# Decay factors and diagonals written by ScalarE, tables cast by GpSimd, the first block transposed tile by tile, and a layernorm scale applied behind the projections

## The chip, the cores and the metric

The kernel runs on one core of one Trainium2 chip, as one program in which every engine has its own instruction stream: PE (TensorE), DVE (VectorE), ACT (ScalarE), POOL (GpSimd) and SP (SyncE, which here only starts DMAs). The metric is device time in microseconds, the median of three runs; lower is better.

## The reference, cut to what matters

Two layers over x of shape (64, 64, 256), that is 4096 tokens of 256 channels:

```python
x = x + wkv(w, u, layernorm(x), ctx)      # scan over the 64 tokens of a sequence:
#   y = (A*p + E*v) / (A*q + E), with E = exp(u + k), then p, q decay by exp(w) and take in exp(k)
x = x + ffn(layernorm(x), router_w, gate_w, up_w, down_w)
# ffn: logits = n @ router_w.T; expert = best of 8; weight = softmax(top-2 logits)[0]
#   out = ((silu(n @ gate_w[e].T) * (n @ up_w[e].T)) @ down_w[e].T) * weight
def layernorm(x): return (x - mean(x)) / sqrt(var(x) + 1e-5)
```

## The kernel before, in words

The work has three stages; every wait is written out by hand with semaphores, and each engine's order is the order of the code.

**Blocks.** 8 blocks of 512 tokens go through a software pipeline (`run_blocks`, one `step` function per engine, step s working on blocks s, s-1, ... s-4). For a block DVE takes the mean and variance of its rows (`stats1`, L901 and L905), ACT makes 1/sqrt (L545, L552), DVE a shift (`shift1`, L912), ACT normalises three of the four 128-row tiles (L560) and POOL the fourth (L432). PE transposes the tiles into PSUM (`to_channels`, L729), ACT takes exponentials (L506, L511), DVE scans along the tokens (`scan`, L921: `sk` sums exp(k), `sv` sums exp(k)v), POOL multiplies (`weigh`, L400), adds (`denominator`, L422) and adds the residual (`residual`, L412). PE adds the numerator up in PSUM with a diagonal matrix of exp(u) as weights (`read_out`, L717, L718), DVE multiplies by the inverse denominator (`divide`, L931), PE makes router logits (`logits`, L687) and rows (`rows`, L707), which go to a table of rows in HBM. The scan reads its decay factors from two PSUM banks that DVE fills once (`setup_decay`, L867 and L868); DVE also fills the diagonals (`setup_router`, L883) and three small bf16 tables (`setup_tables`, L874 to L876), all ahead of the second block's statistics. `first_best` (L965 to L970) finds each token's expert; it runs in four pieces: 16 tiles of 128 tokens in the middle of step 7, between the two halves of `divide`, then 8, 4 and 4 tiles behind the last block.

**Routing.** From the experts found, two matmuls and a chain of DVE instructions make a list that sorts the 4096 tokens by expert into 39 tiles of 128 rows.

**Tiles.** POOL gathers the rows of a tile by indirect DMA (L467). DVE takes mean and variance (`moments` L1091, `join` L1098), and `normalise3` writes the normalised tile `ng` (L1141: subtract the mean, multiply by 1/sqrt) and `z`, the scaled difference of the two best logits (L1144). PE transposes `ng` (L783), ACT copies it (L623), PE runs the gate and up projections (L807), ACT the silu (L630) and a tanh of `z` (L632), DVE the product (`hidden`, L1152), PE transposes it (L818), ACT copies (L646), PE runs the down projection (L827), DVE scales and adds the residual (`finish`, L1167), POOL scatters (L473). For tiles 0 to 2, ACT makes 1/sqrt (`first_rstd`, L637, L640), and then loads the table with Silu (L660); for later groups DVE makes it with 11 small instructions on up to four tiles at once: `with_eps`, `root_seed` and three rounds of `root_square`, `root_times`, `root_better` (L1105 to L1128). PE's step n is: transpose tile n+2, gate and up of n+1, transpose the product of n, down of n-1. DVE's order is written out for the first tiles and a rule (`step3`) for tiles from 7 on.

## Time and profile before

| | us |
|---|---|
| median of three runs | 215.67 (215.56 to 215.81) |
| the profiled execution: time | 215.06 |
| its span in the profile | 213.0 |
| busy in the span: PE, DVE, ACT, POOL | 171.2, 170.3, 109.4, 139.1 |
| granted PE clock, mean | 0.92 of full speed |

The profiled execution is 0.61 us faster than the median, and 2.06 us of its time lie outside its span. The busy shares are averages over three stages with different limits, so the rows below are taken by stage: the blocks up to about 87 us, the routing up to 101.6 us, the tiles up to 208.4 us.

### The profile page before, as it was taken

The page shows a single profiled execution, that of the slowest core. Times are in us where ns is not written, and L with a number is a line of the kernel's source. Part 1 is how long each engine was busy: PE and PEld are TensorE (multiplying, and loading weights), DVE is VectorE, ACT ScalarE, POOL GpSimd, SP SyncE. Part 2 cuts the span into 40 slices and gives each one's busy share as a digit, 9 for nine tenths or more (in the row PEclk, how much of TensorE's full clock was granted, in tenths as well). Part 3 has the DMA queues.
Part 4 walks back from the last instruction along what each step waited for, and adds up shares of the span by engine and source line. Part 5 has one row for each costly group of instructions (what it writes and reads, how often), then busy time and mean ns, then how long its engine had stood idle before and what let it go on. Part 6 is the DMA issues. An engine that isn't in the chain of part 4 may idle for free.

```text
span 213.0 us, 3791 instructions
## 1 busy us (share of the span) xinstructions
PE 171.2 (80%) x824; PEld 120.5 (57%) x825; DVE 170.3 (80%) x618; ACT 109.4 (51%) x296; POOL 139.1 (65%) x141
## 2 busy tenths in 40 slices
PE   0329689499986989622499889999999999999991
PEld 0224366358645467521256557777777777777770
DVE  2999998899999886794689899987978786867431
ACT  3578794998997643420353323444344344434430
POOL 1196994998997972004777777777777777443335
PEclk9999999669999699655569999999999999999999
DMA  6678446876839979591344333323333244211110
GB/s 179 190 267 294 139 158 202 251 240 206 298 92 334 280 203 269 157 283 34 102 108 113 110 102 100 100 86 103 98 102 101 80 98 119 77 38 49 51 41 0
DMA packets 20731, 31.16 MB, mean 146 GB/s; under 512 B 2558, under 2 KB 14342, under 8 KB 20712
## 3 DMA queue, kind: packets, MB, share of 16 engines
q1 hardware_dynamic: 16520, 21.24, 31.7%
q0 software_dynamic: 3744, 9.47, 15.6%
q10 hardware_dynamic: 448, 0.23, 0.4%
q8 instruction: 7, 0.11, 0.2%
q14 instruction: 12, 0.10, 0.2%
HBM read 22.41 MB, written 9.44 MB: 150 GB/s over the span
## 4 chain that ended last, share of the span: by engine, by line
PE 52%; DVE 31%; issue 7%; ACT 5%; DMA 3%; POOL 1%; SPq 1%; DVEq 0%; ACTq 0%; POOLq 0%
PE bank L807 18%; PE bank L827 14%; DVE sv L921 5%; PE bank L717 4%; PE bank L718 4%; PE bank L818 3%; DVE six L901 3%; PE bank L783 3%; DVE sk L921 3%; PE bank L687 2%; DVE six L1091 2%; DVE ng L1141 2%; DMA shared<-x 1%; DMA shared<-x_rows,get_id 1%; ACT shared L560 1%
## 5 line engine op out<-in xcount | busy, mean ns | idle before, releaser
L467 POOL DMA_INDIRECT shared<-x_rows,get_id x39 | 37.8, 969 | 27.3 <-DVE get_id L1071 15.7
L807 PE MATMUL bank<-wgu,ngt 128*128 x156 | 55.4, 479 | 0.0
L473 POOL DMA_INDIRECT out<-ob,put_id x39 | 39.3, 1008 | 24.0 <-DVE ob L1167 16.4
L827 PE MATMUL bank<-wdn,hht 88*128 x156 | 40.1, 380 | 0.0
L807 PEld LDWEIGHTS bank<-wgu,ngt 128*128 128x128 f32 x156 | 27.6, 197 | 9.8 <-issue 1.9
L630 ACT ACTIVATE sg<-bank 128x176 f32<-128x176 f32 x39 | 12.4, 317 | 33.1 <-PE bank L807 33.0
L827 PEld LDWEIGHTS bank<-wdn,hht 88*128 88x128 f32 x156 | 26.5, 190 | 2.3
L623 ACT ACTIVATE ngt<-bank 128x256 f32<-128x256 f32 x39 | 15.0, 384 | 24.8 <-PE bank L783 24.1
L1152 DVE TENSOR_TENSOR hh<-bank,sg 128x176 f32<-128x176 f32 x39 | 13.2, 339 | 17.1 <-ACT sg L630 17.0
L729 PE MATMUL bank<-kc,shared 128*128 128x128 f32 x64 | 11.6, 333 | 17.9 <-ACT shared L560 15.5
L783 PE MATMUL bank<-kc,ng 128*128 128x128 f32 x78 | 16.0, 287 | 9.1 <-DVE ng L1141 9.0
L400 POOL TENSOR_TENSOR ev<-shared 128x512 f32<-128x512 f32 x16 | 20.0, 1273 | 3.4 <-ACT shared L506 3.4
L717 PE MATMUL bank<-ev,diag 128*128 128x512 f32 x32 | 19.2, 687 | 3.2 <-DVE sv L921 2.9
L412 POOL TENSOR_TENSOR x2t<-yt,shared 128x512 f32<-128x512 f32 x14 | 17.7, 1278 | 6.1 <-DVE yt L931 5.9
L729 PEld LDWEIGHTS bank<-kc,shared 128*128 128x128 f32 x64 | 9.0, 171 | 19.8 <-issue 10.7
L1167 DVE SCALAR_TENSOR_TENSOR ob<-bank,wt,shared 128x256 f32<-128x256 f32 x39 | 18.5, 475 | 2.0 <-PE bank L827 2.0
L422 POOL TENSOR_TENSOR eb<-eb,sk 128x504 f32<-128x504 f32 x16 | 19.8, 1261 | 0.0
L921 DVE TENSOR_TENSOR_SCAN sk<-bank,shared 128x512 f32<-128x512 f32 x16 | 18.7, 1201 | 0.8 <-ACT shared L506 0.8
L783 PEld LDWEIGHTS bank<-kc,ng 128*128 128x128 f32 x78 | 11.0, 147 | 14.7 <-DVE ng L1141 10.8
L1141 DVE TENSOR_SCALAR ng<-shared,mv,rstd 128x256 f32<-128x256 f32 x39 | 17.5, 448 | 2.0 <-ACT rstd L640 1.2
L921 DVE TENSOR_TENSOR_SCAN sv<-bank,ev 128x512 f32<-128x512 f32 x16 | 18.6, 1203 | 0.0
L1091 DVE BATCH_NORM_STATS2 six<-shared 128x6 f32<-128x256 f32 x39 | 16.2, 416 | 2.3 <-DMA shared<-x_rows,get_id 2.3
(103 smaller groups left out, 311.2 us busy)
## 6 DMA issues: line engine op xcount, KB each, us to landing
x_rows<-row SPq DMA_DIRECT2D x8, 528.0 KB, 5.5
shared<-ctx_t SPq DMA_DIRECT2D x8, 512.0 KB, 5.5
shared<-x_t SPq DMA_DIRECT2D x8, 512.0 KB, 4.4
shared<-x SPq DMA_DIRECT2D x7, 512.0 KB, 3.6
wgu<-gate_up_t SPq DMA_DIRECT2D x8, 352.0 KB, 5.9
wdn<-down_t SPq DMA_DIRECT2D x8, 176.0 KB
shared<-x_rows,get_id POOLq DMA_INDIRECT x39, 2.8
out<-ob,put_id POOLq DMA_INDIRECT x39, 2.5
```

The costliest lines, as they stand in the source:

```text
L400: nc.gpsimd.tensor_tensor(ev[h][:, g, :], ek[h][:, g, :], vt[h][:, g, :], ALU.mult).then_inc(ev_ready[h], 1)
L422: nc.gpsimd.tensor_tensor(now, now, by_seq(sk[h][:, g, :])[:, :, 0:T - 1], ALU.add)\
L467: pool.indirect_dma_start(out=xg[:, n, :], out_offset=None, in_=scratch, in_offset=bass.IndirectOffsetOnAxis(ap=get_id[:, n:n + 1], axis=0 ...
L473: pool.indirect_dma_start(out=out, out_offset=bass.IndirectOffsetOnAxis(ap=put_id[:, n:n + 1], axis=0), in_=ob[n % 4][:, :], in_offset=Non ...
L717: nc.tensor.matmul(num_ps[g][:, :], diag[:, g, :], ev[h][:, g, :], start=True, stop=False)
L729: last = nc.tensor.transpose(kt_ps[g][:, j * P:(j + 1) * P], xn[h][:, j, g * P:(g + 1) * P], ident)
L783: last = nc.tensor.transpose(ngt_ps[k % 2][:, g * P:(g + 1) * P], ng[k][:, g * P:(g + 1) * P], ident)
L807: last = nc.tensor.matmul(gu_ps[k % 2][:, 0:2 * I], ngt[k][:, g, :], wgu_flat[:, g, bass.ds(at, 2 * I)], start=(g == 0), stop=(g == G - 1))
L827: last = nc.tensor.matmul(o_ps[k % 2][:, 0:C], hht[k][:, a, :], wdn_flat[:, a, bass.ds(at, C)], start=(a == 0), stop=(a == 1))
L921: vec.tensor_tensor_scan(state[h][:, g, :], decay_ps[g][:, :], data[h][:, g, :], 0.0, ALU.mult, ALU.add).then_inc(done[h], 1)
L1091: vec.bn_stats(six3[:, at, :], xg[:, n, 0:C]).then_inc(six3_ready, 1)
L1141: vec.tensor_scalar(ng[k][:, :], xt_[:, 0:C], mv3[:, at, 0:1], rstd3[:, at:at + 1], ALU.subtract, ALU.mult).then_inc(ng_ready[k], 1)
```

## The change

The parts, with the names of the new functions:

- ACT writes the decay factors into the two PSUM banks (`fill_decay`, behind its three first exponentials) and the two diagonals (`fill_diag`, behind the first block's normalisation). DVE keeps only two small memsets, now first in its stream. POOL casts the three tables, behind its memsets. The router's row sum moves ahead of the first `shift1` (`sum_router`).
- PE transposes the first block tile by tile: `first_to_channels` waits for tile 0, tile 1 and then for the last two, where `to_channels` waited for all four.
- `first_best` for tiles 0 to 15 leaves step 7 and is joined with tiles 16 to 23 behind the last block; `divide` runs its halves in one go.
- In the tile stage DVE only subtracts the mean (`centre`). The factor 1/sqrt goes into the silu (as ACT's scale) and into the product (`hidden`, now with a third operand); `z` is made later (`lead_of`). ACT's `first_rstd` is gone, DVE makes every 1/sqrt, for tiles in groups 0-1, 2-3, 4-7, 8-11 and so on. The Silu table loads right after the routing's last ACT instruction. ACT's silu now waits for `z` ahead of the projection.
- DVE's written-out order for the first tiles is new; the rule `step3` starts at tile 5 and takes in a tile's moments 8 tiles ahead (9 before).

```diff
+            pool.wait_ge(const_in, 16)
+            nc.gpsimd.tensor_copy(order_b[:, :], kc[:, K_ORDER:K_ORDER + P])
...
+            def fill_decay():
+                act.wait_ge(decay_ready, 1)
+                act.wait_ge(exp_wu_ready, 1)
+                for g in range(G):
+                    nc.scalar.activation(by_seq(decay_ps[g][:, :])[:, :, 1:T],
+                                         exp_w[:, g:g + 1].unsqueeze(2).to_broadcast([P, SEQ, T - 1]), ACT.Copy)\
+                        .then_inc(decay_ready, 1)
+            def fill_diag():
+                for g in range(G):
+                    last = nc.scalar.activation(diag[:, g, :], ident, ACT.Copy, scale=exp_u[:, g:g + 1])
+                last.then_inc(diag_ready, 1)
             exp_wu()
+            fill_decay()
             act.wait_ge(const_in, 16)
             ln1((0, 0))
             get_rstd1((0, 0))
             normalise((0, 0))
+            fill_diag()
...
+            def first_to_channels():
+                for j in range(JT):
+                    if j < JT - 2:
+                        pe.wait_ge(xn0_ready, j + 1)
+                    else:
+                        pe.wait_ge(xn_ready[0], 2)
+                    for g in range(G):
+                        last = nc.tensor.transpose(kt_ps[g][:, j * P:(j + 1) * P], xn[0][:, j, g * P:(g + 1) * P], ident)
+                        if j == JT - 1:
+                            last.then_inc(kt_ready[0], 1)
...
-                    divide(back(t, 2, 2), (0,))
-                    if s == BLOCKS - 1:
-                        dve.wait_ge(logit_read[0], 2)
-                        dve.wait_ge(logit_read[1], 2)
-                        first_best(0, 4 * JT)
-                    divide(back(t, 2, 2), (1,))
+                    divide(back(t, 2, 2))
...
+            setup_decay()
             setup_bonus()
             stats1((0, 0))
-            setup_tables()
+            sum_router()
             shift1((0, 0))
-            setup_decay()
             setup_router()
...
-            first_best(4 * JT, NT - 2 * JT)
+            first_best(0, NT - 2 * JT)
...
+            nc.scalar.preload_act_table(ACT.Silu)
...
-                nc.scalar.activation(sg[k][:, :], gu_ps[k % 2][:, 0:I], ACT.Silu).then_inc(sg_ready[k], 1)
+                nc.scalar.activation(sg[k][:, :], gu_ps[k % 2][:, 0:I], ACT.Silu, scale=rstd3[:, at:at + 1])\
+                    .then_inc(sg_ready[k], 1)
...
-                vec.tensor_scalar(ng[k][:, :], xt_[:, 0:C], mv3[:, at, 0:1], rstd3[:, at:at + 1],
-                                  ALU.subtract, ALU.mult).then_inc(ng_ready[k], 1)
+                vec.tensor_scalar_sub(ng[k][:, :], xg[:, n, 0:C], mv3[:, n % SLOTS, 0:1]).then_inc(ng_ready[k], 1)
...
-                vec.tensor_tensor(hh[k][:, :], gu_ps[k % 2][:, I:2 * I], sg[k][:, :], ALU.mult).then_inc(hh_ready[k], 1)
+                vec.scalar_tensor_tensor(out=hh[k][:, :], in0=gu_ps[k % 2][:, I:2 * I], scalar=rstd3[:, at:at + 1],
+                                         in1=sg[k][:, :], op0=ALU.mult, op1=ALU.mult).then_inc(hh_ready[k], 1)
```

How DVE's stream changes at three places. First its setup between the first and the second block's statistics; `bank` is the PSUM of the decay factors, `nmr` the shift. Before:

```order
L874 CAST order_b<-kc 128x128
L875 CAST iota_b<-kc 128x128
L876 CAST tile_b<-kc 128x64
L912 SCALAR_TENSOR_TENSOR nmr<-mv,rstd 128x4
L867 MEMSET bank 128x8
L868 COPY bank<-exp_w 128x8x63
L867 MEMSET bank 128x8
L868 COPY bank<-exp_w 128x8x63
L881 TENSOR_REDUCE rsum<-rw 8x1
L883 TENSOR_SCALAR diag<-kc,exp_u 128x128 x2
L886 TENSOR_SCALAR rmean<-rsum 8x1
L888 TENSOR_SCALAR rwc<-rw,rmean 8x256
```

A memset and a copy fill each of the two banks. The same place in the changed kernel, DVE again:

```order
L920 BN_AGGR mv<-six 128x2 x4
L903 TENSOR_REDUCE rsum<-rw 8x1
L927 SCALAR_TENSOR_TENSOR nmr<-mv,rstd 128x4
L897 TENSOR_SCALAR rmean<-rsum 8x1
L899 TENSOR_SCALAR rwc<-rw,rmean 8x256
```

Three casts, two copies and two diagonals are gone from between the first shift and the second block's statistics. The second place is the end of the blocks on DVE: step 7 and what follows, `yt` the divide, `best` to `hot` the search for the expert. Before, step 7:

```order
L931 TENSOR_TENSOR yt<-bank,eb 128x8x63
L965 TENSOR_REDUCE best<-logit 128x16
L966 TENSOR_TENSOR is_best<-logit,best 128x128
L968 TENSOR_TENSOR cand<-is_best,kc 128x128
L969 TENSOR_REDUCE first<-cand 128x16
L970 TENSOR_TENSOR hot<-kc,first 128x8x16
L931 TENSOR_TENSOR yt<-bank,eb 128x8x63
L921 SCALAR_TENSOR_TENSOR sv<-bank,ev 128x512 x2
```

In the changed kernel this search comes behind the last block's scans, on DVE:

```order
L957 TENSOR_TENSOR x2t<-yt,shared 128x512
L980 TENSOR_REDUCE best<-logit 128x24
L981 TENSOR_TENSOR is_best<-logit,best 128x192
L983 TENSOR_TENSOR cand<-is_best,kc 128x192
L984 TENSOR_REDUCE first<-cand 128x24
L985 TENSOR_TENSOR hot<-kc,first 128x8x24
L946 TENSOR_TENSOR yt<-bank,eb 128x8x63 x2
```

Five instructions leave step 7, and the five of the 8-tile piece that stood behind the last block grow to 24 tiles. The third place is DVE's opening of the tile stage (`six` and `mv` the moments, `var`, `rstd` and `root` the 1/sqrt). Before, from the normalised tile 1 on:

```order
L1141 TENSOR_SCALAR ng<-shared,mv,rstd 128x256
L1144 TENSOR_SCALAR z<-shared,rstd 128x1
L1091 BN_STATS six<-shared 128x6
L1098 BN_AGGR mv<-six 128x2
L1091 BN_STATS six<-shared 128x6
L1098 BN_AGGR mv<-six 128x2
L1141 TENSOR_SCALAR ng<-shared,mv,rstd 128x256
L1144 TENSOR_SCALAR z<-shared,rstd 128x1
L1105 TENSOR_SCALAR var<-mv 128x1
L1111 TENSOR_SCALAR rstd<-var 128x1
L1117 SCALAR_TENSOR_TENSOR root<-rstd 128x1
```

Each `ng` there takes an `rstd`, ACT's for tiles 0 to 2. The changed kernel, DVE from tile 0 on:

```order
L1101 BN_STATS six<-shared 128x6
L1108 BN_AGGR mv<-six 128x2
L1146 TENSOR_SCALAR ng<-shared,mv 128x256
L1101 BN_STATS six<-shared 128x6
L1108 BN_AGGR mv<-six 128x2
L1146 TENSOR_SCALAR ng<-shared,mv 128x256
L1115 TENSOR_SCALAR var<-mv 128x2
L1121 TENSOR_SCALAR rstd<-var 128x2
L1127 SCALAR_TENSOR_TENSOR root<-rstd 128x2
L1132 TENSOR_TENSOR root<-root,var 128x2
L1138 SCALAR_TENSOR_TENSOR rstd<-root,rstd 128x2
```

The centred tile comes right behind its own statistics, and the 1/sqrt of tiles 0 and 1 behind both.

## Rows read from the trace of the kernel before

**Rows 1.** Windows by stage: length; busy of each engine; granted clock; DMA

```profile
9.30:69.60 60.30, 47.52 (x233) 32.03 (x231) 57.34 (x130) 50.25 (x106) 50.67 (x45) 0.94 0.68 223
...
101.60:126.50 24.90, 20.44 (x77) 12.78 (x77) 21.63 (x103) 10.08 (x35) 18.93 (x20) 0.82 0.41 107
126.50:208.40 81.90, 81.85 (x392) 60.43 (x392) 61.81 (x292) 33.89 (x128) 53.50 (x54) 1.00 0.28 83
```

**Rows 2.** Chain that ended last, tile stage: start, us, what

```profile
132.13 1.19 PE bank L807 x4
...
201.86 1.19 PE bank L807 x4
```

**Rows 3.** Timeline of the start: start, us, engine, line, instruction, [idle before, releaser]

```profile
2.58 0.43 SPq L347 DMA_DIRECT2D shared<-x  x1
...
6.31 0.30 ACT L545 ACTIVATE lnv<-mv,kc 128x4 f32<-128x4 f32 x1 [1.81 <-DVE mv L905]
...
7.07 1.58 ACT L560 ACTIVATE shared<-shared,nmr,rstd 128x256 f32<-128x256 f32 x3 [0.23 <-DVE nmr L912]
7.14 0.55 POOL L432 TENSOR_SCALAR shared<-shared,rstd,nmr 128x256 f32<-128x256 f32 x1 [5.83 <-DVE nmr L912]
...
8.79 1.94 PE L729 MATMUL bank<-kc,shared 128*128 128x128 f32 x8 [8.79 <-ACT shared L560]
...
9.30 1.39 DVE L901 BATCH_NORM_STATS2 six<-shared 128x6 f32<-128x256 f32 x4
...
10.67 2.48 POOL L400 TENSOR_TENSOR ev<-shared 128x512 f32<-128x512 f32 x2 [2.98 <-ACT shared L506]
...
12.19 0.98 DVE L912 SCALAR_TENSOR_TENSOR nmr<-mv,rstd 128x4 f32<-128x4 f32 x1
```

**Rows 4.** DMA issues up to 6 us: KB each, us to landing

```profile
shared<-x SPq DMA_DIRECT2D x1, 512.0 KB, 5.0
```

**Rows 5.** Timeline of step 7 of the blocks

```profile
64.62 1.29 DVE L966 TENSOR_TENSOR is_best<-logit,best 128x128 f32<-128x128 f32 x1
64.66 0.70 ACT L525 ACTIVATE eb<-eb,down_by 128x504 f32<-128x504 f32 x1
...
65.73 1.32 POOL L412 TENSOR_TENSOR x2t<-yt,shared 128x512 f32<-128x512 f32 x1
...
65.95 1.25 DVE L968 TENSOR_TENSOR cand<-is_best,kc 128x128 f32<-128x128 f32 x1
...
68.36 2.33 DVE L921 TENSOR_TENSOR_SCAN sv<-bank,ev 128x512 f32<-128x512 f32 x2
...
69.62 2.03 PE L717 MATMUL bank<-ev,diag 128*128 128x512 f32 x2 [2.40 <-DVE sv L921]
```

**Rows 6.** The window behind that wait of PE

```profile
69.60:73.00 3.40, 3.38 (x4) 1.47 (x5) 3.40 (x8) 1.94 (x3) 3.40 (x4) 0.52 0.95 266
```

**Rows 7.** Timeline behind the last block's scans

```profile
78.91 0.21 DVE L965 TENSOR_REDUCE best<-logit 128x8 f32<-128x64 f32 x1
...
80.75 0.68 DVE L931 TENSOR_TENSOR yt<-bank,eb 128x504 f32<-128x504 f32 x1 [0.59 <-ACT eb L525]
```

**Rows 8.** Timeline there, from 82 us

```profile
81.84 3.74 PE L687 MATMUL bank<-rwt,x2t 128*128 128x8 f32 x31
```

**Rows 9.** Timeline of the opening of the tile stage

```profile
102.83 0.41 DVE L1141 TENSOR_SCALAR ng<-shared,mv,rstd 128x256 f32<-128x256 f32 x1 [0.60 <-ACT rstd L640]
...
106.31 1.28 ACT L660 ACT_TABLE_LOAD   x1
...
107.20 0.16 DVE L1117 SCALAR_TENSOR_TENSOR root<-rstd 128x1 f32<-128x1 f32 x1
...
107.59 0.20 DVE L1128 SCALAR_TENSOR_TENSOR rstd<-root,rstd 128x1 f32<-128x1 f32 x1
```

**Rows 10.** The same stage up to the steady pace

```profile
126.49 0.44 PE L783 MATMUL bank<-kc,ng 128*128 128x128 f32 x2 [0.80 <-DVE ng L1141]
...
129.26 0.38 PE L783 MATMUL bank<-kc,ng 128*128 128x128 f32 x2
```

More of the change, by code:

```diff
@@ L561, in normalise @@
                                                 bias=nmr1[h][:, j:j + 1], scale=rstd1[h][:, j:j + 1])
+                    if t == (0, 0) and j < JT - 2:
+                        last.then_inc(xn0_ready, 1)
                 last.then_inc(xn_ready[h], 1)
@@ L652, in step3 @@
                 if live(s, 1):
-                    silu(ahead(t, 1))
+                    silu(ahead(t, 1), (4 * odd + t[1] + 1) % SLOTS)
                 evacuate_h(t)
-            first_rstd(0)
-            first_rstd(1)
             evacuate3((0, 0))
-            first_rstd(2)
-            nc.scalar.preload_act_table(ACT.Silu)
             evacuate3((0, 1))
-            silu((0, 0))
+            silu((0, 0), 0)
             run_tiles(act, step3)
@@ L922, in scan, with divide @@
                                            ALU.mult, ALU.add).then_inc(done[h], 1)
-            def divide(t, parts=(0, 1)):
+            def divide(t):
                 i, h = t
                 wait(dve, x2t_ready[h], 2 * i)
-                for g in parts:
+                for g in range(G):
                     wait(dve, num_ready[h], 2 * i + g + 1)
@@ L1187, in step3 @@
             def step3(n):
-                new = n + 9 if n + 9 < TILES else None
-                g = (n + 5) // 4
-                rooted = n >= 7 and 4 * g < TILES
+                new = n + 8 if n + 8 < TILES else None
+                g = (n + 3) // 4
                 a, b = 4 * g, min(4 * g + 4, TILES)
                 c = ROOT_STEPS * (g + 1)
-                first, second = rooted and n % 4 == 3, rooted and n % 4 == 0
+                first, second = a < TILES and n % 4 == 1, a < TILES and n % 4 == 2
                 if n + 3 < TILES:
-                    normalise3(n + 3)
+                    centre(n + 3)
                 if first:
@@ L1227, in step3 @@
                     root_square(a, b, c + 5)
-            for n in range(ACT_TILES - 1):
-                look(n)
-                normalise3(n)
+                if n + 2 < TILES:
+                    lead_of(n + 2)
+            look(0)
+            centre(0)
+            look(1)
+            centre(1)
+            first_turn(0, 2)
             look(2)
+            centre(2)
+            turn(0, 2, 1)
             look(3)
-            normalise3(2)
-            first_turn(3, 4)
-            look(4)
@@ L1261, in _ @@
             weight(3)
[L1262 removed]
+            turn(4, 8, 2)
+            lead_of(4)
             look(8)
+            centre(6)
+            finish(1)
             look(9)
[L1266 to L1268 removed]
             hidden(4)
             weight(4)
+            lead_of(5)
+            look(10)
+            centre(7)
+            finish(2)
             look(11)
[L1273 to L1275 removed]
```

125 lines of the change are left out of this document (46 added, 79 removed).

## The prediction

> **What bounds the kernel now.** I read the page's shares first and then left them, since they mix stages, and went to the windows by stage, the chain of waits, and the timelines around the places that the change touches. In the windows [rows 1] the reader is to see a different limit in each stage. In the blocks (9.30 to 69.60 us) DVE works 57.34 of 60.30 us, with ACT and POOL at 50 each: DVE is nearest to being the bound, but all three wait for one another. In the tiles from 126.50 on PE works 81.85 of 81.90 us at full clock: PE alone sets the pace. The chain there shows it [rows 2]: the same piece at 132.13 and at 201.86 with 28 tiles between, so 69.73/28 = 2.49 us a tile. Between them lies the opening of the tile stage (101.60 to 126.50): PE 20.44 of 24.90 us and partly at half clock (0.82 granted), DVE 21.63. Here DVE feeds PE late. So an edit pays at the start, at the end of the blocks or in the opening; in the steady tiles it pays nothing unless it slows PE.
>
> **The start.** The row that decides is the second block's statistics, at 9.30 [rows 3], the first thing that DVE does for the pipeline after the first shift, done when ACT starts on it at 7.07. In those 2.2 us stand two copies, two diagonals and the router's four instructions; of them about half a microsecond stays (two small router instructions). The second block's rows were issued at 2.58 [rows 3] and land 5.0 us later [rows 4], at 7.6. So the statistics can start at about 7.6, 1.7 earlier; that is the upper end of this term. The work has gone elsewhere. ACT's fills of 504 elements are not in the trace; its nearest instruction of that length took 0.70 us [rows 5], so two take 1.4, in a gap of 1.81 ahead of 6.31 [rows 3]; at twice that they would hold the start by 1.0, at less they gain nothing. POOL's three casts have no row either; 0.55 us for a normalised tile of twice the width, at 7.14 [rows 3], is a ceiling for each, 1.65 in all, in POOL's 5.83 us of idling before it: nothing, and 0 to 0.5 if they start late.
>
> What is late next is the exponentials of the first block. PE takes 1.94 us for eight transposes and starts them 1.7 us behind ACT's start at 7.07 [rows 3]. Tile by tile, the first four are done while ACT still normalises, and behind its end at 8.65 four are left, 0.97 us: all eight are there at about 9.7 instead of 10.73. The two diagonals on ACT, at half the width of the tiles that it normalises in 0.53 us each, take 0.5 to 1.0 us and fit, or nearly, between 8.65 and the first exponential; I take 0.5. So the exponentials and the first scan come about 0.9 us earlier. Then there is a second shift, at 12.19, that took 0.98 us and ended at 13.17, just as POOL's two multiplications from 10.67 (2.48 us) ended at 13.15 [rows 3]: DVE stood in front of POOL. Would it stand there again? In step 7, `is_best` ended at 65.91, though POOL's next instruction is shown from 65.73 and `cand` at 65.95 had to wait for that one [rows 5]: DVE gets in between two POOL instructions. With the scan 0.9 us earlier the shift arrives during the first multiplication and can slip in behind it. The second block's normalisation is then held by ACT's own two exponentials, about 1 us earlier than now. POOL's additions for the first block gain only about 0.4, since POOL's own chain starts from the first exponential. Bounds for the start: 0.3 to 1.7. I take 0.9, the exponentials' gain, on the assumption that it runs through the seven later blocks.
>
> **The end of the blocks.** In step 7 the search for the expert holds DVE for some 3.4 us: `is_best` and `cand` take 1.29 and 1.25 us, most of it waiting for POOL [rows 5]. Without it the second half of the divide waits for ACT's inverse, done at 64.66 + 0.70 = 65.36 [rows 5], and takes 0.68 [rows 7], so the scan starts at about 66.05 instead of 68.36. That gain of 2.3 us is the upper end, for PE waited 2.40 us for just this scan, at 69.62 [rows 5]. But POOL gains less: its second residual addition, released by the divide just before 68.36, would start when the first ends, at 65.73 + 1.32 = 67.05, so 1.3 earlier. And the search comes back: 24 tiles instead of 8 behind the last block. A reduction over 64 elements takes 0.21 us there, the divide over 504 takes 0.68 [rows 7], so 192 take about 0.35; five such with their waits, taken as 0.04 each, are 1.95 us against the 1.25 that the 8 tiles need by the same sum, 0.7 more. Now DVE idles 0.59 before the last block's divide at 80.75 [rows 7], which would cover most of the 0.7; but that idling was for ACT, and goes when ACT comes earlier. Followed through, the residual's half on DVE ahead of the search waits for POOL's half and so moves by POOL's 1.3, the search ends 0.6 earlier than now, the last divide moves from 80.75 to about 79.55, and with it the last logits, by 1.2 us. I take 1.2, minus 0.3 for what follows.
>
> That is PE's clock. Behind PE's wait before 69.62 the granted clock from 69.60 to 73.00 was 0.52 of full speed, that is the lower level of 1.2 GHz, and the first two matmuls took 2.03 us [rows 5, 6]. The earlier scan takes this wait away, but PE, then ahead, waits some 2.3 us for the last block's logits. 31 of these matmuls take 3.74 us at the full clock [rows 8], so the last 16 take 1.9, and 3.8 at half the clock. If the clock falls there, the term is 1.2 - 1.9 = -0.7. The Trainium skill speaks against the change at this point: its page TensorE: Matmul & The Clock Gate, section on HAM oscillation, says that a matmul burst behind a wait starts again at the low clock, which would make the term -0.7. The trace agrees for the wait before 69.62; of the new one no run here shows it. Bounds: -0.7 to 2.3; I take 0.9.
>
> **The routing** keeps its instructions; the Silu table's load moves under PE's matmuls there: nothing.
>
> **The opening of the tiles.** Removed: ACT's three 1/sqrt pairs, for which DVE waited 0.60 us before tile 0 at 102.83 [rows 9] and again before tile 1, and the table load of 1.28 us at 106.31 [rows 9], behind which stood tile 1's copy. Moved on DVE: 44 small instructions of 1/sqrt ahead of tile 8's `ng` become 33. Each costs 0.19 us start to start (107.20 to 107.59 are two [rows 9]), so 2.1 us less. Two `z` (0.18 each) move behind that point: 0.4. Added: `centre` must wait for the moments of its own tile, 0.12 more each for some four tiles, and a gather's landing before tile 1, 0.35; the product with three operands is taken as 0.03 dearer, six times. Sum on DVE: 1.2 + 2.1 + 0.4 - 0.5 - 0.35 - 0.2 = 2.65 us by which tile 8's `ng` comes earlier. It ends PE's wait at 126.49 [rows 10]. PE's next step came 2.77 us later, at 129.26 [rows 10]; from then on 2.49. With DVE ahead this step too takes about 2.5: 0.3 more. In all 2.95; I take 3.0. The upper end: by DVE's waits and instructions alone no more than 1.2 + 2.1 + 0.4 + 0.3 = 4.0. The lower end is the two waits of 0.60 alone, 1.2: the rest could be eaten by the first products, which now stand behind two groups of 1/sqrt on DVE.
>
> **Steady tiles.** The silu's scale may add 0.1 us to ACT, the product 0.03 to DVE. PE wants the product of a tile only in its next step, behind the next tile's projections, so both lie beside PE's 2.49 us: nothing. ACT's silu now queues its copies behind a wait for `z`, made a step earlier: nothing either.
>
> Sum: 0.9 + 0.9 + 3.0 = 4.8 us. From the profiled 215.06 (span 213.0 and 2.06 around it) that gives 210.26; the median of the runs lies 0.61 higher, so 215.67 - 4.8 = 210.87, and I say **210.9**.
>
> **Rivals.**
> (a) Only the opening pays; start and end are eaten, the one by POOL, the other by the low clock: 0.3 - 0.7 + 2.6 = 2.2, so 213.5. For it speaks that POOL is as full as ACT [rows 1] and gains only 0.4 at the start; against it that DVE, the fullest, gains about 1.
> (b) All runs to its upper ends but for half of the last block's: 1.5 + 1.5 + 3.8 = 6.8, so 208.9. For it: the clock would stay up through 69 to 73 us. Against it: POOL and ACT hold each step too.
> (c) Slower: PE stays at half clock in the opening. DVE now puts 22 instructions of 1/sqrt ahead of or around the first two products, and if PE idles between its first steps, the clock that rises within the opening (0.82 on average [rows 1]) rises only some steps later. At half clock a tile costs about 5.0 instead of 2.49; four such steps cost 10 us, less the 4.8: 5.2 slower, 220.9. It decides from the point where two more steps run at half clock (5.0 us). Against it: tile 1's copy no longer stands behind the table load, so PE's first two projections follow on each other with no gap, earlier than now.
> (d) No change: the blocks' gains are taken back and the opening's first products hold PE as long as the 1/sqrt did: 215.7.
>
> **How the numbers follow.** Forecast 0.68 (own range 209.6 to 212.4), (a) 0.13, (b) 0.11, (c) 0.05, (d) 0.03. The range for 8 in 10 takes in the forecast, part of (b) and most of (a): 208.9 to 213.6. A difference under 0.2% (0.43 us) is about what a measurement here cannot tell from none. Faster 0.92, same 0.03, slower 0.05.
>
> **What would show it.** Right: DVE's second statistics at about 7.6 us; the scan behind step 7's divide at least 2 us earlier; tile 0's `ng` right behind its moments; tile 8's transposes 3 us nearer to the first gathered tile than the 24.9 us of now (101.6 to 126.49). Wrong: statistics that wait for rows, a granted clock of half in the last logits, a step of PE over 2.6 us behind tile 8, or a steady pace other than 2.49.

## The result, and the profile after

The changed kernel takes 210.03 us (median of four runs, 209.06 to 210.65) beside 215.74 of the kernel before in the same rounds; the ratio is 0.971, with an interval of 0.963 to 0.978. That is 5.7 us, where 4.8 were forecast. Six later runs of the same kernel (e4_again below) have a median of 210.73 beside 216.36, which is 5.6 us. With three executions of the slower state left out, the kernel before spreads from 215.2 to 218.6 us over all rounds, the changed one from 209.1 to 211.6. The profiled execution took 210.65 us, the slowest of the four, with a span of 208.6, so the two traces differ by 4.4 us only. Most of that difference of 1.3 sits in block 1, as shown below.

First the windows by stage, the same columns as in [rows 1] (length; busy time of PE, PE's weight load, DVE, ACT, POOL; granted clock; DMA). The second line is the opening from the first gathered tile to tile 8's transposes, the third the tiles from there.

```profile
9.30:69.60 60.30, 50.55 (x235) 33.06 (x234) 54.24 (x126) 50.25 (x109) 52.10 (x47) 0.94 0.69 224
...
99.75:122.25 22.50, 19.01 (x77) 12.49 (x78) 20.30 (x92) 8.17 (x28) 17.01 (x19) 0.87 0.40 109
122.25:208.40 86.15, 81.84 (x393) 60.34 (x391) 63.35 (x303) 36.79 (x128) 57.87 (x58) 1.00 0.27 82
```

DVE still works 54 of 60 us in the blocks, POOL has come near it with 52. The opening is 22.50 us long where it was 24.90, and in the steady tiles PE is busy without a pause up to 200 us (77.75 of 77.75 us from 122.25 on; the rest of the third window is the tail behind the last tile): the limit there is the old one. Its chain shows projections 2.49 us apart as before [rows 2].

The start, all engines in one timeline (start, us, engine, line, instruction, idle before and its releaser):

```profile
4.58 1.10 ACT L615 ACTIVATE bank<-exp_w 128x504 f32<-128x504 f32 x2
...
7.80 1.39 DVE L916 BATCH_NORM_STATS2 six<-shared 128x6 f32<-128x256 f32 x4
...
8.97 0.68 ACT L621 ACTIVATE diag<-kc,exp_u 128x128 f32<-128x128 f32 x2
...
10.06 1.09 ACT L509 ACTIVATE shared<-bank 128x512 f32<-128x512 f32 x2 [0.41 <-PE bank L763]
...
10.81 2.49 POOL L398 TENSOR_TENSOR ev<-shared 128x512 f32<-128x512 f32 x2 [2.58 <-ACT shared L509]
...
11.83 0.26 DVE L927 SCALAR_TENSOR_TENSOR nmr<-mv,rstd 128x4 f32<-128x4 f32 x1
```

ACT's two fills take 1.10 us together, the diagonals 0.68, POOL's casts 0.29, 0.29 and 0.24. The second statistics start at 7.80 instead of 9.30 [rows 3], and the second shift takes 0.26 instead of 0.98: it ends between POOL's two multiplications of 10.81. But the first exponential starts at 10.06 (before: 9.92).

Then the same timeline on PE alone, in block 1. Each line is a pair of matmuls over 512 or 504 columns.

```profile
16.45 2.08 PE L729 MATMUL bank<-ev,diag 128*128 128x512 f32 x2
18.31 1.89 PE L730 MATMUL bank<-sv,kc 128*128 128x504 f32 x2
19.99 1.14 PE L729 MATMUL bank<-ev,diag 128*128 128x512 f32 x2
```

A pair takes 1.01 us at full rate and about 2 at half. PE came to full rate only within the third pair here, and DVE's second scan of the values started at 22.62; in the trace of before it was 22.10. So in these two executions the start gained 1.09 at the first scan (13.14 for 14.23; 1.50 from the first moments, which came 0.41 later here) and had lost it, and 0.5 more, one block later. The granted clock of these first 22 us reads 1.00 in the windows, so the half rate here is read from durations and not from the clock's records.

At the end of the blocks, POOL, DVE and PE of the changed kernel:

```profile
65.76 2.53 POOL L410 TENSOR_TENSOR x2t<-yt,shared 128x512 f32<-128x512 f32 x2
```

```profile
66.05 0.68 DVE L946 TENSOR_TENSOR yt<-bank,eb 128x504 f32<-128x504 f32 x1 [1.07 <-ACT eb L528]
66.64 2.33 DVE L936 TENSOR_TENSOR_SCAN sv<-bank,ev 128x512 f32<-128x512 f32 x2
...
77.32 0.34 DVE L980 TENSOR_REDUCE best<-logit 128x24 f32<-128x192 f32 x1
...
79.14 0.68 DVE L946 TENSOR_TENSOR yt<-bank,eb 128x504 f32<-128x504 f32 x1
...
81.12 0.69 DVE L957 TENSOR_TENSOR x2t<-yt,shared 128x512 f32<-128x512 f32 x1
```

```profile
67.91 1.12 PE L729 MATMUL bank<-ev,diag 128*128 128x512 f32 x2
...
74.51 0.84 PE L719 MATMUL bank<-kc,x2t 128*128 128x128 f32 x4 [0.75 <-ACT row L502]
75.14 1.92 PE L729 MATMUL bank<-ev,diag 128*128 128x512 f32 x2
...
80.10 3.72 PE L699 MATMUL bank<-rwt,x2t 128*128 128x8 f32 x32
```

These answer to [rows 5, 7, 8]. The divide waits for ACT's inverse and the scan follows at 66.64 (before 68.36); PE's wait of 2.40 us is gone. POOL runs its two additions without a gap, so its last one came 1.5 us earlier. Before, its row was

```profile
65.73 1.32 POOL L412 TENSOR_TENSOR x2t<-yt,shared 128x512 f32<-128x512 f32 x1
68.52 1.26 POOL L412 TENSOR_TENSOR x2t<-yt,shared 128x512 f32<-128x512 f32 x1 [1.47 <-DVE yt L931]
```

with 1.47 us of waiting for just this divide. The search over 24 tiles takes 1.9 us, from 77.32 on; the last divide comes at 79.14 for 80.75, and the last logits at 80.10 for 81.82. PE's clock fell all the same, in the pair at 75.14 and the one behind it. The window there (columns as above):

```profile
75.00:78.00 3.00, 3.00 (x6) 1.47 (x5) 2.97 (x9) 2.52 (x4) 1.85 (x2) 0.50 0.88 247
```

Granted is 0.50, the lower level, but DVE is busy with the search until 79.2 and waits only 0.48 us for PE, at 80.30, ahead of the second half of the divide. In e9 (below) these pairs ran at full rate, and the stretch was no shorter for it (C in the table: 63.21 and 62.97). The lines of e9 on DVE, and PE's line behind them, show why:

```profile
77.82 1.27 DVE L952 TENSOR_TENSOR yt<-bank,eb 128x504 f32<-128x504 f32 x2
79.22 1.26 DVE L963 TENSOR_TENSOR x2t<-yt,shared 128x512 f32<-128x512 f32 x1
```

```profile
80.54 2.00 PE L703 MATMUL bank<-rwt,x2t 128*128 128x8 f32 x16 [1.75 <-DVE x2t L963]
```

There the divide runs without a wait, but DVE's addition behind it then falls beside POOL's (78.67 to 79.93) and takes 1.26 us instead of the 0.69 at 81.12 above. Counted from the last block's scan, the addition ends after 8.31 us in e9 and after 8.32 in the changed kernel's first profile: what the wait cost in one, the addition cost in the other.

The opening on PE: transposes of a tile (L808), projections (L832), transposes of the product (L843).

```profile
100.84 0.69 PE L808 MATMUL bank<-kc,ng 128*128 128x128 f32 x2 [5.63 <-DVE ng L1146]
...
105.46 1.40 PE L832 MATMUL bank<-wgu,ngt 128*128 x4
107.87 0.42 PE L843 MATMUL bank<-kc,hh 128*88 128x128 f32 x2 [1.01 <-DVE hh L1161]
...
110.24 0.42 PE L843 MATMUL bank<-kc,hh 128*88 128x128 f32 x2 [0.40 <-DVE hh L1161]
...
116.91 0.44 PE L808 MATMUL bank<-kc,ng 128*128 128x128 f32 x2 [0.32 <-DVE ng L1146]
...
122.25 0.38 PE L808 MATMUL bank<-kc,ng 128*128 128x128 f32 x2
...
124.86 0.38 PE L808 MATMUL bank<-kc,ng 128*128 128x128 f32 x2
```

PE's first transposes come 1.09 us behind the first gathered tile's statistics (99.75; before the change 1.71 behind), tile 8's transposes wait no more [rows 10], and from 122.25 to tile 9 it is 2.61 us. What PE still waits for is the first products (1.01 and 0.40) and tile 6 (0.32).

### The profile page after: what moved, and what is told of

Read it like the earlier page. It is cut to its first block, busy times and chain, and to the rows that moved or that the text cites. A ratio compares the mean times of both kernels' runs of the same rounds, so it can differ in the third digit from the quotient of the medians.

```text
span 208.6 us, 3816 instructions
## 1 busy us (share of the span) xinstructions
PE 171.6 (82%) x824; PEld 120.6 (58%) x825; DVE 165.9 (80%) x606; ACT 112.9 (54%) x294; POOL 140.0 (67%) x144
## 4 chain that ended last, share of the span: by engine, by line
PE 63%; DVE 16%; ACT 8%; issue 6%; DMA 3%; POOL 1%; SPq 1%; DVEq 0%; ACTq 0%; POOLq 0%
PE bank L832 20%; PE bank L852 14%; PE bank L729 6%; PE bank L730 5%; PE bank L699 4%; PE bank L808 4%; PE bank L843 4%; DVE sv L936 3%; PE bank L741 3%; ACT shared L563 2%; PE bank L719 2%; DMA shared<-x 2%; DVE six L916 1%; ACT shared L509 1%; DVE six L1101 1%
## 5 line engine op out<-in xcount | busy, mean ns | idle before, releaser
L832 PE MATMUL bank<-wgu,ngt 128*128 x156 | 54.3, 471 | 0.0
L654 ACT ACTIVATE sg<-bank,rstd 128x176 f32<-128x176 f32 x39 | 15.9, 408 | 36.0 <-PE bank L832 30.3
L832 PEld LDWEIGHTS bank<-wgu,ngt 128*128 128x128 f32 x156 | 27.3, 195 | 9.1 <-issue 0.7
L1161 DVE SCALAR_TENSOR_TENSOR hh<-bank,rstd,sg 128x176 f32<-128x176 f32 x39 | 15.5, 396 | 14.4 <-ACT sg L654 14.2
L808 PE MATMUL bank<-kc,ng 128*128 128x128 f32 x78 | 15.9, 286 | 6.6 <-DVE ng L1146 6.6
L410 POOL TENSOR_TENSOR x2t<-yt,shared 128x512 f32<-128x512 f32 x14 | 17.6, 1277 | 5.3 <-DVE yt L946 5.2
L730 PE MATMUL bank<-sv,kc 128*128 128x504 f32 x32 | 18.4, 662 | 0.0
L1101 DVE BATCH_NORM_STATS2 six<-shared 128x6 f32<-128x256 f32 x39 | 16.3, 417 | 2.5 <-DMA shared<-x_rows,get_id 2.5
L808 PEld LDWEIGHTS bank<-kc,ng 128*128 128x128 f32 x78 | 11.1, 147 | 11.7 <-DVE ng L1146 7.6
L699 PEld LDWEIGHTS bank<-rwt,x2t 128*128 128x128 f32 x128 | 15.5, 192 | 3.3 <-issue 3.3
L843 PEld LDWEIGHTS bank<-kc,hh 128*88 128x88 f32 x78 | 9.3, 123 | 12.9 <-issue 6.2
```

Of the source, the lines that this page charges most:

```text
L699: last = nc.tensor.matmul(logits_of(t)[:, j, :], x2t[h][:, g, j * P:(j + 1) * P], rwt[:, g, :], start=(g == 0), stop=(g == G - 1))
L730: nc.tensor.matmul(by_seq(num_ps[g][:, :])[:, :, 1:T], ident, by_seq(sv[h][:, g, :])[:, :, 0:T - 1], start=False, stop=True).then_inc(num_ ...
L808: last = nc.tensor.transpose(ngt_ps[k % 2][:, g * P:(g + 1) * P], ng[k][:, g * P:(g + 1) * P], ident)
L832: last = nc.tensor.matmul(gu_ps[k % 2][:, 0:2 * I], ngt[k][:, g, :], wgu_flat[:, g, bass.ds(at, 2 * I)], start=(g == 0), stop=(g == G - 1))
```

## The experiments

All ratios are to the kernel before in the same rounds, with 95% intervals. Those intervals are about 1% wide, and the median of the kernel before differs between the rounds (216.4 us in those of e1 to e8, 217.4 in those of e9 to e11, 216.3 in that of e12), so differences of 1 us between variants are read from four stretches of the traces instead, one trace for each variant. All but B repeat far better than the times: A, from the first moments (DVE's aggregates) to the first scan of the values; B, from there to the second scan; C, from there to the first matmul of the routing; D, from the first gathered tile to tile 9's transposes. Each is the difference of two starts in that trace.

| kernel | median us | ratio | A | B | C | D |
|---|---|---|---|---|---|---|
| before | 215.74 | 1 | 8.40 | 7.87 | 65.26 | 27.67 |
| after | 210.03 | 0.971 (0.963 to 0.978) | 6.90 | 9.48 | 62.97 | 25.11 |
| e1_tiles | 213.65 | 0.987 (0.981 to 0.994) | 8.40 | 8.90 | 66.64 | 25.07 |
| e2_search | 214.51 | 0.991 (0.988 to 0.994) | 8.40 | 9.19 | 63.27 | 27.60 |
| e3_start | 214.89 | 0.991 (0.987 to 0.996) | 6.90 | 8.86 | 65.87 | 27.69 |
| e4_again | 210.73 | 0.974 (0.968 to 0.980) | 6.90 | 8.42 | 62.96 | 25.04 |
| e5_warm_start | 211.18 | 0.974 (0.969 to 0.980) | 6.92 | 9.62 | 63.05 | 25.14 |
| e6_warm_open | 211.10 | 0.975 (0.969 to 0.981) | 6.90 | 8.38 | 63.00 | 25.08 |
| e7_one_group | 209.98 | 0.971 (0.965 to 0.976) | 6.90 | 8.78 | 62.98 | 24.22 |
| e8_whole_block | 210.81 | 0.974 (0.969 to 0.980) | 7.20 | 8.81 | 62.97 | 25.08 |
| e9_warm_full | 210.21 | 0.969 (0.963 to 0.974) | 6.91 | 7.83 | 63.21 | 25.08 |
| e10_dve_setup | 211.45 | 0.974 (0.969 to 0.979) | 8.13 | 8.54 | 63.26 | 25.02 |
| e11_best | 209.32 | 0.966 (0.960 to 0.972) | 6.92 | 7.84 | 63.15 | 24.22 |
| e12_before_warm | 214.91 | 0.994 (0.991 to 0.998) | 7.91 | 7.81 | 65.32 | 27.62 |

**The parts alone.** Three kernels take one part each, on the kernel before, and a fourth is the changed kernel again. The lines are those of the change itself, so one or two of each stand here: the tile stage (e1), the search (e2), the start (e3).

```diff
-            def normalise3(n):
...
+            def centre(n):
...
+            def lead_of(n):
...
-                        first_best(0, 4 * JT)
...
-            first_best(4 * JT, NT - 2 * JT)
+            first_best(0, NT - 2 * JT)
...
+            fill_decay()
...
+            fill_diag()
...
+            first_to_channels()
```

> The kernel before with only the change of the tile stage (mean subtracted ahead of the transposes, scale in the silu and in the product, all 1/sqrt on DVE). Theory of the trace: the opening of the tile stage gains 2.4 us (24.9 to 22.5 from the first gathered tile to tile 8's transposes) and nothing else moves: 2.2 to 2.7 us faster than before. Prediction as written: 3.0. Rival, the opening's gain depends on the earlier stages (gathers that land in another order, a warmer PE at entry): under 1.5 us.

> The kernel before with only the search for the expert taken out of step 7 and put behind the last block (24 tiles there). Theory of the trace: this alone made the 1.8 us by which the first gathered tile came earlier, 1.8 to 2.4 us faster. Prediction as written: 0.9 faster. Rival, the gain needs the earlier start, since POOL and ACT hold step 7: 0 to 0.5 faster.

> The kernel before with only the edits of the start (decay factors and diagonals on ScalarE, tables on GpSimd, first block transposed tile by tile, second statistics earlier). Theory of the trace: the 0.9 us won by the first scans is lost again at block 1, where PE's two pairs of matmuls take 2 us each at the low clock: between 0.4 faster and 0.6 slower. Prediction as written: 0.9 faster, all of it running through to the end. Rival, the loss at block 1 was the late landing of the first rows in that one execution: 0.6 to 1.3 faster in the median of the runs.

> The changed kernel itself, once more. Its four executions spread over 1.6 us, those of before over 0.25. If the spread comes from where PE's clock rises or falls, this profile shows other steps at half clock than the first one and its time differs by as much; if it comes from the rows that landed 0.4 us late, the first shift starts at 6.9 us instead of 7.3 and the whole is 0.4 faster. Median 209.5 to 210.5.

The medians fall by 2.7, 1.9 and 1.5 us beside 216.36 of before in these rounds; the whole change by 5.6. So the parts add (6.1), to within the intervals, and each interval lies below a ratio of 1. The opening's and the search's terms came as the theories of the trace said; the start's did not: it is faster than the 0.4 at most of its theory, and a little beyond the 1.3 of the rival. The 210.73 of e4_again lies just above the 209.5 to 210.5 expected, and its expectation's small spread of the kernel before did not last. Stretch D says that the opening is worth 2.56 us, and worth it whatever comes before: 25.02 to 25.14 in the eight traces with its order, 27.60 to 27.69 in the four with the old one. Stretch A says that the start's edits are worth 1.50 at the first scan, always; stretch B, which no edit was aimed at, ranges over 1.3 us with the same start (before 7.87, e2 9.19) and over 1.1 in two executions of the very same kernel (after 9.48, e4_again 8.42). The loss at block 1 was thus no price of the change. In the first profile it adds up as 0.41 for the late first rows, less 1.50 in A, plus 1.61 in B: 0.52 at the second scan. The late rows don't explain it: in e4_again they came later still (first moments at 6.42 for 6.24), and its span is 0.9 shorter. There the first two pairs of PE's block 1 were

```profile
16.61 1.94 PE L729 MATMUL bank<-ev,diag 128*128 128x512 f32 x2
18.39 1.01 PE L730 MATMUL bank<-sv,kc 128*128 128x504 f32 x2
```

so one slow pair where the first profile had two and a bit. In stretch C the old order costs 65.3 to 66.6 and the new 63.0 to 63.3. One thing that makes the old one vary stands in e1's trace, PE behind the last step:

```profile
79.90 1.91 PE L705 MATMUL bank<-ev,diag 128*128 128x512 f32 x2
81.61 1.30 PE L706 MATMUL bank<-sv,kc 128*128 128x504 f32 x2
```

Two pairs at half rate again, as in the changed kernel at 75.14, but here the last divide waited for them (1.78 us of DVE's idling at 83.00), because the search over 8 tiles was over at 81.2. This may also be what spreads the times of the kernel before, but only four executions of the old order have a trace, so that is not shown.

**The clock in block 1.** Extra transposes, whose result nobody reads, keep PE at work: 8 and 12 in e5, as here, 11 and 22 in e9.

```diff
+            def warm(n, at):
+                for k in range(n):
+                    nc.tensor.transpose(at[:, (k % 4) * P:(k % 4 + 1) * P], ident, ident)
...
+            warm(8, bank[2])
             first_to_channels()
+            warm(12, bank[2])
```

> The changed kernel with 20 extra transposes of the identity on PE, written to a bank that nobody reads: 8 ahead of the first block's and 12 between the first and second block's, so that PE is at full clock when block 1 comes. Theory 1 (in block 1 the late rise of PE's clock, at 18.4 to 20.7 us, decides when the second scan starts and makes most of the spread between executions): PE's four pairs in block 1 take 1.0 us each, the scan goes from 21.7 to 23.7 (six profiles) to about 20.5 to 21, 0.8 to 1.6 us faster in the median of the runs and a spread under 1 us. Rival (block 1 is held by DVE, POOL and ACT; PE's clock is beside the path): within 0.3 of the changed kernel.

```profile
9.72 2.77 PE L684 MATMUL bank<-kc 128*128 128x128 f32 x12
13.93 1.97 PE L745 MATMUL bank<-kc,shared 128*128 128x128 f32 x8 [1.44 <-ACT shared L563]
...
16.14 2.08 PE L733 MATMUL bank<-ev,diag 128*128 128x512 f32 x2
```

This did not do what it was meant to. The extra work ended 1.4 us before the next transposes, the pairs still ran at half rate, and neither theory was tested.

> The changed kernel with 33 extra transposes of the identity on PE instead of the 20 of the earlier run, 11 ahead of the first block's and 22 behind them, so that PE has no gap of more than 0.2 us from 5.1 us on until the clock is up. In the earlier run the gaps of 0.80 and 1.44 us stayed and the four pairs of block 1 still took 2.08, 1.89, 1.31 and 1.01 us. Theory 1 (the second scan waits for PE's half rate in block 1): the four pairs take 1.0 to 1.1 us each, the second scan comes 7.6 to 8.0 us behind the first (8.4 to 9.6 in the profiles of the changed kernel), 0.6 to 1.4 us faster than the changed kernel. Rival (DVE, POOL and ACT hold block 1): pairs at 1.0 us, second scan still 8.4 or more behind the first, time unchanged.

```profile
8.26 2.10 PE L767 MATMUL bank<-kc,shared 128*128 128x128 f32 x8 [0.15 <-ACT shared L563]
10.15 2.80 PE L684 MATMUL bank<-kc 128*128 128x128 f32 x22
14.36 1.09 PE L745 MATMUL bank<-kc,shared 128*128 128x128 f32 x8 [1.41 <-ACT shared L563]
...
15.60 1.13 PE L733 MATMUL bank<-ev,diag 128*128 128x512 f32 x2
```

```profile
19.94 1.24 DVE L952 TENSOR_TENSOR yt<-bank,eb 128x504 f32<-128x504 f32 x2
21.11 2.32 DVE L942 TENSOR_TENSOR_SCAN sv<-bank,ev 128x512 f32<-128x512 f32 x2
```

Now the 22 transposes take 0.13 us each instead of 0.23, everything behind them runs at full rate, the two halves of the divide follow each other without a wait, and the second scan starts 7.83 us behind the first, where it was 8.4 to 9.6. The first theory holds for the stretch, here and once more in e11: PE's rate in block 1 is on the path. In the time it doesn't show. The ratio is 0.969 where e4_again has 0.974, but the kernel before was a microsecond slower in these rounds; the median itself, 210.21, lies between the 210.03 and 210.73 of the changed kernel, not 0.6 to 1.4 below them as expected.

> The kernel before with 36 extra transposes of the identity on PE, 14 ahead of the first block's and 22 behind them, so that block 1 runs at full rate here too, as with the 33 in the changed kernel (second scan at 21.11, 7.83 us behind the first). Theory (the start's gain of about 1 us is real and runs on, and only the clock's rise, which comes at another time in each execution, covers it in single profiles): first scan at 14.2 to 14.5, second 7.8 to 7.9 us behind it at 22.0 to 22.4, so 0.9 to 1.3 us behind the changed kernel with the same extra work; 0 to 1.2 us faster than before. Rival (with PE at full rate, block 1 is held by something that the start's edits don't move): second scan at 21.1 to 21.5.

```profile
8.90 1.10 PE L733 MATMUL bank<-kc,shared 128*128 128x128 f32 x8 [0.53 <-ACT shared L560]
...
14.60 1.19 PE L733 MATMUL bank<-kc,shared 128*128 128x128 f32 x8 [2.20 <-ACT shared L560]
...
16.03 2.08 PE L721 MATMUL bank<-ev,diag 128*128 128x512 f32 x2
```

Here the first block's transposes ran fast (8.90), but PE waited 2.20 us ahead of the second block's, and behind those one pair and part of the next were slow again (2.08 and 1.50 us). The second half of the divide waited only 0.19 us for them, so B is 7.81 nonetheless. The second scan stands 15.72 us behind the first moments; in e9 and in e11, below, 14.74 and 14.76. That is the start's gain with the clock nearly taken out: 1.0 us, and it is still there one block on. Without the extra work the same sum, A and B, is 16.3 to 17.6 us in the three traces with the old start and 15.3 to 16.4 in the five with the whole new one. Both expectations missed the second scan's own time (21.74): the first rows landed 0.35 earlier than in e9, and the fast first transposes shortened A by 0.5.

**What the start is made of.**

Of the changed kernel's start, e8 undoes the transposes tile by tile (the first three lines), e10 the move of fills, diagonals and casts to ACT and POOL.

```diff
-            first_to_channels()
-            run_blocks(step, 1, 2)
+            run_blocks(step, 0, 2)
...
-            fill_decay()
...
-            fill_diag()
...
+            setup_tables()
             shift1((0, 0))
+            setup_decay()
```

> The changed kernel with the first block transposed as a whole again (all four tiles normalised first, then half by half), the rest of the start as changed. Prediction as written (the transposes tile by tile bring the exponentials 0.9 us forward): 0.9 slower. Theory of the trace (the first exponential starts at 10.06 against 9.92 before, since the first half of the channels is now complete only with the second; what the start gains comes from the second block's statistics and shift): within 0.3 of the changed kernel, first exponential within 0.2 us of it.

> The changed kernel with the decay factors, the diagonals and the tables written by DVE again in the order of before, the first block still transposed tile by tile. Theory (what the start gains comes from DVE's second statistics and its second shift, not from the transposes): second statistics at about 9.3 to 9.7 us again, the shift again behind POOL's two multiplications, first scan of the values 0.9 to 1.1 us later, 0.6 to 1.5 us slower than the changed kernel. Rival (DVE's early work has slack, and the gain of the start is the transposes'): within 0.3 of the changed kernel.

ACT's first exponential of e8, and three DVE instructions of e10:

```profile
10.36 0.60 ACT L509 ACTIVATE shared<-bank 128x512 f32<-128x512 f32 x1 [0.69 <-PE bank L741]
```

```profile
9.68 1.39 DVE L921 BATCH_NORM_STATS2 six<-shared 128x6 f32<-128x256 f32 x4
...
12.57 0.70 DVE L932 SCALAR_TENSOR_TENSOR nmr<-mv,rstd 128x4 f32<-128x4 f32 x1
...
14.33 2.31 DVE L941 TENSOR_TENSOR_SCAN sv<-bank,ev 128x512 f32<-128x512 f32 x2
```

Whole blocks cost 0.30 in stretch A and no time that can be measured: the first exponential starts 4.09 us behind the moments instead of 3.82. DVE's own setup costs 1.23: the second statistics are back at 9.68 and the shift takes 0.70. So the start's 1.50 is four fifths the setup work taken from DVE, one fifth the transposes. The 1.23 is a little more than the 0.9 to 1.1 expected, and the first exponential of e8 moved by 0.27, where under 0.2 was expected. In the time e10's ratio can't be told from e4's; its median, 211.45, is 0.7 above e4's.

**The opening.**

In e6 PE gets extra transposes behind the routing's last matmul (the first line), in e7 the first four tiles are one group.

```diff
+            warm(20, bank[6])
...
-            return n // 2 if n < 4 else n // 4 + 1
+            return n // 4
...
-            first_turn(0, 2)
...
-            first_turn(2, 4)
...
+            first_turn(0, 4)
```

> The changed kernel with 20 extra transposes on PE between the last matmul of the routing and the first tile's transposes, where PE waited 5.6 us, so that it enters the tiles at full clock. Theory 1 (in the opening DVE feeds PE, the half clock of the first tiles lies beside DVE's waits): 22.4 to 22.5 us from the first gathered tile to tile 8's transposes as before the extra work, within 0.2 us of the changed kernel. Rival (the half clock of the first two tiles, 1.1 us for each pair of projections, is part of the path): 1.0 to 2.3 us faster.

> The changed kernel with the 1/sqrt of the first four tiles worked out in one group of four instead of two groups of two: 22 small DVE instructions ahead of tile 8 instead of 33. Theory 1 (DVE's 1/sqrt still holds the opening; PE's waits there for the products and for tile 6 are 1.01, 0.40 and 0.32 us): 0.7 to 1.5 us faster. Rival (PE is already the bound of the opening, and the first product is as late as now since four tiles must have landed): within 0.3.

e6 brought the clock to 1.00 (98 to 100 us), but PE still waited 2.26 us for tile 0, and the first projections ran at 0.50 again: not the test that was meant. The profiles of after and e4_again make one. Tile 1's projections took 1.40 us in the one and in the other

```profile
104.59 2.55 PE L832 MATMUL bank<-wgu,ngt 128*128 x4
...
123.97 0.38 PE L808 MATMUL bank<-kc,ng 128*128 128x128 f32 x2
```

2.55, with D at 25.11 and 25.04. Half rate for one more tile costs nothing there, since DVE's products come late: where PE is quicker it waits 1.01 us for the first product (107.87), in e4_again it doesn't wait for it. e7 shows DVE's side, on PE:

```profile
107.00 0.51 PE L843 MATMUL bank<-kc,hh 128*88 128x128 f32 x2
...
115.20 0.44 PE L808 MATMUL bank<-kc,ng 128*128 128x128 f32 x2 [0.16 <-DVE ng L1146]
...
122.95 0.38 PE L808 MATMUL bank<-kc,ng 128*128 128x128 f32 x2
```

The first product comes without a wait, tile 6's wait falls to 0.16, and D is 0.8 to 0.9 us shorter (24.22): DVE's 1/sqrt still held the opening. The median of 209.98 is 0.8 to 1.2 below those of e5, e6 and e8 in the same rounds, with overlapping runs, and no lower than the first 210.03 of the changed kernel.

**Both together.**

> Both together on the changed kernel: one group of 1/sqrt for the first four tiles, and the 33 extra transposes at the start. If both terms stand and add, 0.7 from the opening and 0.6 to 1.4 from block 1: a ratio to the kernel before of 0.964 to 0.968, 208.3 to 209.2 us where before takes 216.0. If only the group stands: 0.970, as the group alone.

B is 7.84 and D 24.22, as in the two alone, and the median is the lowest of all, 209.32 us. The ratio of 0.966 lies inside what was expected, but thanks to the 217.4 of the kernel before in these rounds; the time is just above the 208.3 to 209.2 expected. It beats the kernel before clearly; against the changed kernel the intervals overlap, and the 0.8 in D and the 0.6 or more in B are what speaks for it.

## Why the prediction was right, and where not

The direction and the time hold: 210.9 forecast, 210.03 measured, inside the forecast's own range. No rival came, though the first median lies nearly as far from the 208.9 of (b) as from the forecast. The sum was 0.9 us short, and it is as near as that partly by luck: the start and the end were taken too small (by 0.1 to 0.6 and by 1.0 to 1.4), the opening too large by 0.4.

**The start (0.9 taken).** The second statistics (7.6 forecast, 7.80 measured), the costs on ACT and POOL, and the shift that slips between POOL's two multiplications came as written (the router has three instructions there, not four, which changes nothing). The step that failed is "the exponentials and the first scan come about 0.9 us earlier" by transposing tile by tile. Each half of the channels is complete only with the last tile, so the first exponential, which used to start behind four transposes, now waits for all eight. The sum took the end of all eight before (10.73) for its start. From the first moments it gains 0.27 us (3.82 for 4.09), and e8 without it loses 0.30 in all. Nor was the exponential what the first scan waited for: before, that scan (of exp(k), at 11.09) stood right behind DVE's second aggregates (10.79, 0.38 us), with the exponential done at 10.52. In the changed kernel it waits 1.02 us for the exponential (at 10.69), so only there do the transposes count. Taking the setup work from DVE gave the other 1.2. The assumption that the gain runs through the later blocks holds with PE at full rate (1.0 by e9 and e12); in one execution the clock may cover it, as in the first profile.

**The end of the blocks (0.9 taken).** This is the mis-sized term. e2 alone is 1.9 us faster, and stretch C is 2.3 shorter than in before's trace (2.1 between e12 and e9). The step that held the term down is "POOL gains less": the scan's gain of up to 2.3 was cut to POOL's 1.3, and the last divide with it. The runs show the scan's gain passed on. From the scan ahead of step 7's divide to the scan behind it the old order takes 9.34 to 9.65 us in its four traces, the new one 7.22 to 7.39 in its ten; the next step is 6.80 to 7.37 for 7.33 or 7.34. The longer search gives back 0.4: from the last block's scan to the routing it is 12.07 to 12.15 us in the ten, and 11.67 in before and e12. In the profiled pair POOL's last addition came 1.5 earlier, the last divide 1.6 (79.14 for 80.75; 79.55 was written), with the search at 1.9 us for 1.95; C shows more than these since it starts from the second scan, 0.52 late in this trace.

The 0.3 taken off for PE's clock was not needed. The clock did fall, though not in the last logits (3.72 us for 32, full rate) but in the pairs ahead of them, at 75.14. The Trainium skill's page TensorE: Matmul & The Clock Gate, section on HAM oscillation, describes short bursts of matmuls that each start at the low clock behind a DMA wait longer than the burst. The trace has no such wait at this place: PE waited 0.75 us, for ACT. That wait does not decide by itself either: all 14 traces have it, and in five of them (before, e3, e9, e11, e12) the pairs behind it ran at full rate. Why the clock falls in the other nine stays open. What the fall cost is another matter: nothing that the traces show, since the 12.07 to 12.15 us hold with it and without it: the search covers most of it, and where it doesn't, the addition behind the divide takes the difference (the lines of e9 above). The wait of PE for the last logits that the prediction feared came in e9 (1.75 us) and e11 (1.74), with C at 63.21 and 63.15. The old order had no such cover: its stretch C was 0.6 (e3) and 1.4 us (e1) longer in executions with PE at half rate behind 74 us (the pairs of e1 above; e3's last 32 logits took 4.79 us) than in the profile of before, which had none there.

**The opening (3.0 taken).** 2.40 to tile 8 and 0.16 more to tile 9, 2.56 in all. The count of instructions stands (44 to 33), and the small terms were near: a landing of 0.33 for 0.35, the product 0.05 dearer where 0.03 was taken (0.39 for 0.34). The term is too high by 0.4. PE no longer waits for tile 8, so it had become the limit there, and DVE's last quarter of a microsecond of lead bought nothing; that this is the whole difference is argued, not shown. Rival (c), half clock in the opening, decides from two more steps at half rate; there were none, and the one in which after and e4_again differ cost nothing.

**Routing and steady tiles (0 taken).** First routing matmul to first gathered tile: 14.23 before, 14.16 after. Tiles 2.49 us apart in both.

Of "what would show it", the statistics and tile 0's `ng` came as said. Tile 8's transposes came 2.40 us nearer to the first gathered tile, not 3, and the step behind tile 8 took 2.61, just over the 2.6 that was to count as wrong; the tiles from 9 on keep 2.49. The scan behind step 7's divide came 1.72 us earlier in the profiled pair, less than the 2 asked for, because the second scan was 0.52 late; from scan to scan it is 7.23 us in step 7 where it was 9.65, 2.42 less.

## What to carry to other kernels

Ask of a moved piece of work what waits it will hide where it lands, not only what it frees where it left: the search paid twice, since on its new place it covers most of PE's slow stretch. When one execution's trace contradicts a sum, compare stretches between fixed points over several executions before blaming an edit; here A and D repeat to 0.1 us, C in its new order to 0.3, and B varies by 1.3. A ratio moves with its denominator too: the kernel before was a microsecond slower in one set of rounds, which made e9 and e11 look better than their own times. Splitting a producer into tiles helps only if some consumer can start on a part: here each consumer needs a piece of every tile.

## What the runs showed of the hardware

The moment at which PE came to full rate at the program's start differed from one execution to the next of the same kernel: by the start of the second pair (e4_again, by 18.4 us) or within the third (after, behind 20 us), with PE working without a gap from 14.4 and 14.2 on. With PE at work from 5.50 us on and no gap above 0.15 us until 12.9 (e9), it was at full rate in the extra transposes from 10.15 on (0.13 us each), and still at 14.4, behind a wait of 1.41. For the early stretch the granted clock reads 1.00 while transposes take 0.24 us instead of 0.13, so the durations have to be looked at. Such extra work shortened B by 0.5 us or more at the start, while in the routing (e6) the first projections behind the next wait of 2.26 us ran at half rate all the same. DVE's addition over 512 columns took 1.26 us beside POOL's and 0.69 behind it (e9, after), its shift of four elements 0.98 us at the end of POOL's two multiplications and 0.26 between them.
